# A mixture of experts on one core: a row buffer for each expert, all fetches ahead of the scatters, the weight split moved beside the router, and a slot table from two digits

### What does this kernel compute?

```python
logits = x @ wr                      # x: 2048 x 128, wr: 128 x 8
probs = softmax(logits)
top1 = argmax(probs);  top2 = argmax(where(m1 > 0, -inf, logits))
loc1 = cumsum(m1) - 1;  loc2 = cumsum(m2) - 1 + m1.sum(0)
m1 = m1 * (loc1 < C);  m2 = m2 * (loc2 < C)          # C = 512 slots per expert
t1, t2 = (probs * m1).sum(-1), (probs * m2).sum(-1)  # then divided by their sum
buf[top1, s1] = x;  buf[top2, s2] = x                # 8 x 512 x 128
h = relu(einsum('ecd,edf->ecf', buf, w1) + b1)       # w1: 8 x 128 x 512
y = (einsum('ecf,efd->ecd', h, w2) + b2) * 0.8       # w2: 8 x 512 x 128
moe = g1 * y[top1, s1] + g2 * y[top2, s2]
out = x + layernorm(x_norm + moe)    # outer residual and norm around the layer
```

### What does the change do?

- Each expert has a row buffer of its own, and GpSimd issues all 32 fetches before the first scatter; the result rows have a ring of four buffers, not two.
- The raw weights of experts 2 to 7 are loaded into buffers that are used later for rows and results. Their split is made in the `experts` block: ScalarE's part after the exponential, GpSimd's part before its fetches. TensorE waits for the low parts.
- The slot table: each column matrix is multiplied by two digits (row in the tile, number of the tile), and one product with 64 columns in fp32r gives both; the one-hot matrices are made by eight wide comparisons and not by 32 small operations. Several temporaries lie in buffers that are used later for something else.
- The results are read back in quarters, not halves.

```diff
 def attention_output(...):            # sync
             for e in range(2, NE):
-                ew.load(sp, a, e, raw[e], w_loaded[e])
+                ew.load(sp, a, e, ew.unsplit(e, er), ew.loaded)
...                                    # gpsimd
-            for e in range(2, NE):
-                pool.wait_ge(w_hi_ready, e - 1)
-                ew.pool_lo(pool, e, raw[e])
...                                    # scalar
-            for e in range(2, NE):
-                w_hi(e)
...
+class ExpertRows:
+    def __init__(self, nc, ctx):
+        sb = lambda name, shape: ctx.enter_context(nc.sbuf_tensor("er_" + name, shape, F32))
+        self.rows = [sb(f"rows{e}", [P, CHUNK, D]) for e in range(NE)]
+        self.back = [sb(f"back{w}", [P, NT, D]) for w in range(2)]
...
+    def unsplit(self, e, er):
+        of = er.rows[2 * e - 4:2 * e - 2] if e < 6 else [er.back[1][:, 8 * e - 48 + 4 * k:8 * e - 44 + 4 * k, :] for k in range(2)]
+        w1, w2 = [t[:, :, :] for t in of]
+        return w1.rearrange("p j d -> p (j d)"), w2
...
 def experts(...):
-    RING = 4
+    AHEAD, Y_RING = 8, 4
...                                    # sync
-            for half in range(2):
-                t = slice(NT // 2 * half, NT // 2 * (half + 1))
+            for q in range(4):
+                t = slice(NT // 4 * q, NT // 4 * (q + 1))
                 for w in range(2):
...                                    # gpsimd
+            for e in range(2, NE):
+                pool.wait_ge(w_hi_ready, e - 1)
+                ew.pool_lo(pool, e, ew.unsplit(e, er)).then_inc(w_lo_ready, 1)
...
             def fetch(e):
-                if e >= RING:
-                    pool.wait_ge(rows_turned, e - RING + 1)
...
             pool.wait_ge(ro.rows_stored, 16)
+            pool.wait_ge(w_lo_ready, NE - 2)
             pool.wait_ge(source_ready, 1)
-            for e in range(RING - 1):
+            for e in range(AHEAD):
                 fetch(e)
             pool.wait_ge(target_ready, 1)
             for e in range(NE):
-                if e + RING - 1 < NE:
-                    fetch(e + RING - 1)
                 scatter(e)
+                if e + AHEAD < NE:
+                    fetch(e + AHEAD)
...                                    # scalar
             act.activation(probs[:, :, :], cand[:, :, :], ACT.Exp).then_inc(exp_ready, 1)
+            act.wait_ge(ew.loaded, 32 * (NE - 2))
+            for e in range(2, NE):
+                ew.scalar_hi(act, e, ew.unsplit(e, er)).then_inc(w_hi_ready, 1)
...                                    # vector
+            link(dve.tensor_scalar(tile_of[:, :], ro.row[:, :], ro.row[:, 0:1], 1.0 / P, ALU.subtract, ALU.mult))
...
-            dve.tensor_tensor(column[:, :, :], over[:, :, 0:n], over[:, :, 1:n + 1], ALU.subtract)\
+            dve.wait_ge(ro.rows_stored, 16)
+            link(dve.tensor_tensor(column[:, :, :], over[:, :, 0:n], over[:, :, 1:n + 1], ALU.subtract))
+            dve.tensor_scalar(digits[:, :, 0, :], column[:, :, :], ro.row[:, 0:1], None, ALU.mult)
+            dve.tensor_tensor(digits[:, :, 1, :], column[:, :, :],
+                              tile_of[:, :].rearrange("p (c o) -> p c o", o=1).to_broadcast([P, 2 * NT, n]), ALU.mult)\
                .then_inc(column_ready, 1)
...
-            for c in range(2 * NT):
-                dve.tensor_scalar(back[c % 2][:, c // 2, :], ro.iota, unit[:, c:c + 1], ro.row[:, c:c + 1],
-                                  ALU.is_equal, ALU.mult).then_inc(unit_ready, 1)
+            for q in range(4):
+                t = slice(NT // 4 * q, NT // 4 * (q + 1))
+                for w in range(2):
+                    of = unit[:, :].rearrange("p (i w o) -> p i w o", w=2, o=1)[:, t, w, :]
+                    dve.tensor_tensor(at_unit[w][:, t, :],
+                                      ro.iota.rearrange("p (o u) -> p o u", o=1).to_broadcast([P, NT // 4, P]),
+                                      of.to_broadcast([P, NT // 4, P]), ALU.is_equal).then_inc(unit_ready, 1)
...
             link(dve.tensor_copy(found[:, :], ps_t[:, 0:n]))
+            link(dve.scalar_tensor_tensor(out=found[:, :], in0=ps_t[:, n:2 * n], scalar=float(P), in1=found[:, :],
+                                          op0=ALU.mult, op1=ALU.add))
...
-                if e >= 2:
-                    dve.wait_ge(y_scattered[e % 2], ROW_LOADS * (e // 2))
-                dve.tensor_copy(y_rows[e % 2][:, :, :].rearrange("p j d -> p (j d)"), ps_b[:, :])\
+                if e >= Y_RING:
+                    dve.wait_ge(y_scattered[e % Y_RING], ROW_LOADS * (e // Y_RING))
+                dve.tensor_copy(y_rows[e % Y_RING][:, :, :].rearrange("p j d -> p (j d)"), ps_b[:, :])\
                    .then_inc(y_rows_ready, 1)
...                                    # tensor
                 pe.wait_ge(h_lo_ready, e + 1)
+                if e >= 2:
+                    pe.wait_ge(w_lo_ready, e - 1)
...
-                pe.wait_ge(unit_ready, c + 1)
-                ins = pe.matmul(ps_t[:, 0:N_SLOT_COL], back[c % 2][:, c // 2, :], column[:, c, :],
+                pe.wait_ge(unit_ready, 2 * (c // 8) + c % 2 + 1)
+                ins = pe.matmul(ps_t[:, 0:2 * N_SLOT_COL], at_unit[c % 2][:, c // 2, :],
+                                digits[:, c, :, :].rearrange("p d n -> p (d n)"),
                                 start=(c == 0), stop=(c == 2 * NT - 1))
```

More of the change, by code:

```diff
@@ L1527, in __init__, with attention_output @@
         self.rows_stored = ctx.enter_context(nc.semaphore("ro_rows_stored"))
-def attention_output(nc, a, z, ho, ew, ro, ident, scr):
+class ExpertRows:
[3 more added lines that the diff above has]
+        self.back = [sb(f"back{w}", [P, NT, D]) for w in range(2)]
+def attention_output(nc, a, z, ho, ew, er, ro, ident, scr):
     with ExitStack() as ctx:
@@ L1546, in attention_output @@
         b2_rows = sb("b2_rows", [NE, P])
-        raw = {e: (sb(f"w1_{e}", [P, FF]), sb(f"w2_{e}", [P, FT, D])) for e in range(2, NE)}
         norm_3 = Norm(nc, sb, sem, "norm_3")
         loaded = sem("loaded")
-        w_loaded = {e: sem(f"w_loaded{e}") for e in range(2, NE)}
-        w_hi_ready = sem("w_hi_ready")
         chain_d = sem("chain")
@@ L1583, in _ @@
             pool.memset(wr[:, NE:32], 0.0).then_inc(wr_zeroed, 1)
-            for e in range(2, NE):
-                pool.wait_ge(w_hi_ready, e - 1)
-                ew.pool_lo(pool, e, raw[e])
         @block.scalar
         def _(act):
-            def w_hi(e):
-                act.wait_ge(w_loaded[e], 32)
-                ew.scalar_hi(act, e, raw[e]).then_inc(w_hi_ready, 1)
             norm_3.scalar_sqrt(act)
@@ L1664, in sb @@
             return ctx.enter_context(nc.sbuf_tensor("ew_" + name, shape, dt))
-        self.raw = [(sb(f"w1_{e}", [P, FF]), sb(f"w2_{e}", [P, FT, D])) for e in range(2)]
+        self.raw = [(sb(f"w1_{e}", [P, FF])[:, :], sb(f"w2_{e}", [P, FT, D])[:, :, :]) for e in range(2)]
         self.hold(ctx, range(2))
+    def unsplit(self, e, er):
+        of = er.rows[2 * e - 4:2 * e - 2] if e < 6 else [er.back[1][:, 8 * e - 48 + 4 * k:8 * e - 44 + 4 * k, :] for k in range(2)]
+        w1, w2 = [t[:, :, :] for t in of]
+        return w1.rearrange("p j d -> p (j d)"), w2
     def hold(self, ctx, experts):
@@ L1673, in hold @@
             self.part[e] = {p: (sb(f"w1_{p}{e}", [P, FF]), sb(f"w2_{p}{e}", [P, FT, D])) for p in W_PARTS}
+        self.loaded = ctx.enter_context(self.nc.semaphore(f"ew_loaded{experts[0]}"))
     def load(self, sp, a, e, raw, loaded):
-        sp.dma_start(raw[0][:, :], a["w1"][e]).then_inc(loaded, 16)
-        sp.dma_start(raw[1][:, :, :], a["w2"].rearrange("e (f p) d -> e p f d", p=P)[e]).then_inc(loaded, 16)
+        sp.dma_start(raw[0], a["w1"][e]).then_inc(loaded, 16)
+        sp.dma_start(raw[1], a["w2"].rearrange("e (f p) d -> e p f d", p=P)[e]).then_inc(loaded, 16)
     def scalar_hi(self, act, e, raw):
         w1, w2 = self.part[e]["hi"]
-        act.activation(w1[:, :], raw[0][:, :], ACT.Copy)
-        return act.activation(w2[:, :, :], raw[1][:, :, :], ACT.Copy)
+        act.activation(w1[:, :], raw[0], ACT.Copy)
+        return act.activation(w2[:, :, :], raw[1], ACT.Copy)
     def pool_lo(self, pool, e, raw):
@@ L1686, in pool_lo, with experts @@
             hi, lo = self.part[e]["hi"][k][all_of], self.part[e]["lo"][k][all_of]
-            ins = pool.tensor_tensor(lo, raw[k][all_of], hi.bitcast(F32), ALU.subtract)
+            ins = pool.tensor_tensor(lo, raw[k], hi.bitcast(F32), ALU.subtract)
         return ins
-def experts(nc, a, x1, z, ew, ro, ident, scr, out):
-    RING = 4
+def experts(nc, a, x1, z, ew, er, ro, ident, scr, out):
+    AHEAD, Y_RING = 8, 4
     with ExitStack() as ctx:
@@ L1706, in experts @@
         ps_b = ctx.enter_context(nc.psum_tensor("ps_b", [P, BANK], F32))
-        rows = [sb(f"rows{b}", [P, CHUNK, D]) for b in range(RING)]
+        rows, back = er.rows, er.back
         full = sb("full", [P, BANK])
```

(80 more changed lines are left out.)

### What does the profiler show before the change?

How to read it: one execution, slowest core, us unless ns; L and a number is a source line. 1 busy time by engine, 2 the same in 40 slices (tenths; PEclk the granted TensorE clock), 3 DMA queues, 4 the chain that set the end, 5 groups by cost and what they waited for, 6 DMA issues and landing times. The chain is left out here.

```text
span 1184.2 us, 16444 instructions
## 1 busy us (share of the span) xinstructions
PE 950.1 (80%) x5629; PEld 490.6 (41%) x5629; DVE 894.5 (76%) x1294; ACT 742.2 (63%) x1372; POOL 264.8 (22%) x551
## 2 busy tenths in 40 slices
PE   4889994497999999999999999999999732565250
PEld 2579893242333333333333333333333232444240
DVE  5876667486899999999999999999999346342226
ACT  4742522566788888888888888888888730253221
POOL 1400000166431111112211111111111132433450
PEclk9989998698999999999999999999999975577675
DMA  6122030132121122122122122212211250110214
GB/s 149 71 64 87 10 65 10 41 143 74 18 46 34 39 50 49 37 51 49 43 48 55 34 49 50 52 28 41 49 14 16 27 155 0 32 22 23 31 36 106
DMA packets 74411, 59.18 MB, mean 50 GB/s; under 512 B 50063, under 2 KB 66615, under 8 KB 71735
## 3 DMA queue, kind: packets, MB, share of 16 engines
q1 hardware_dynamic: 69020, 52.74, 18.4%
q0 software_dynamic: 2080, 4.20, 1.6%
q10 hardware_dynamic: 3228, 1.18, 0.5%
HBM read 33.58 MB, written 10.49 MB: 37 GB/s over the span
## 5 line engine op out<-in xcount | busy, mean ns | idle before, releaser
L1374 DVE TENSOR_REDUCE at_maxes<-ps_m 128x1 f32<-128x1024 f32 x512 | 603.8, 1210 | 47.1 <-PE ps_m L1452 42.0
L1329 ACT ACTIVATE at_prob<-ps_s 128x512 f32<-128x512 f32 x1008 | 520.8, 605 | 113.0 <-PE ps_s L1437 112.9
L1452 PE MATMUL ps_m<-so_k,so_q 64*128 64x512 f32 x1024 | 408.9, 467 | 5.1 <-DVEq L1406 4.2
L1437 PE MATMUL ps_s<-so_q,so_k 64*128 64x512 f32 x1008 | 369.5, 446 | 26.9 <-ACT at_prob L1329 11.3
L1437 PEld LDWEIGHTS ps_s<-so_q,so_k 64*128 64x128 f32 x1008 | 167.7, 185 | 322.3 <-ACT at_prob L1329 296.9
L1468 PE MATMUL ps_o<-at_prob,so_v 128*32 128x512 f32 x2048 | 274.3, 608 | 0.0
L1452 PEld LDWEIGHTS ps_m<-so_k,so_q 64*128 64x128 f32 x1024 | 170.1, 185 | 49.6 <-DVE at_maxes L1374 29.7
L1251 POOL TENSOR_TENSOR so_neg_parts<-at_neg,at_zeros 128x4 fp32r<-128x4 f32 x64 | 13.0, 203 | 510.1 <-DVE at_neg L1380 510.1
L1468 PEld LDWEIGHTS ps_o<-at_prob,so_v 128*32 128x32 f32 x2048 | 40.3, 108 | 65.1 <-ACT at_prob L1329 44.6
L1840 ACT ACTIVATE ex_h_hi<-ps_t,ro_be,ro_g 128x512 fp32r<-128x512 f32 x8 | 6.3, 788 | 77.4 <-PE ps_t L2036 77.4
L1394 DVE RECIPROCAL at_den<-at_whole 64x64 f32<-64x64 f32 x64 | 35.1, 548 | 21.2 <-POOL at_whole L1260 19.4
(11 more groups left out here) (314 smaller groups left out, 1136.2 us busy)
## 6 DMA issues: line engine op xcount, KB each, us to landing
at_groups<-at_o_out SPq DMA_DIRECT2D x256, 32.0 KB, 2.1
so_k<-scr_k SPq DMA_DIRECT2D x30, 256.0 KB
so_q<-scr_q SPq DMA_DIRECT2D x60, 128.0 KB
so_q<-at_neg_T SPq DMA_DIRECT2D x256, 1.0 KB
ao_w<-in_L_ffn_w_dram SPq DMA_DIRECT2D x12, 256.0 KB, 5.8
hy_m_fwd<-in_c_fwd_dram SPq DMA_DIRECT2D x1, 2112.0 KB, 8.2
hy_m_inv_i<-in_c_inv_dram SPq DMA_DIRECT2D x1, 2112.0 KB, 8.1
hy_spec_re<-hy_spec_re SPq DMA_DIRECT2D x2, 1056.0 KB, 7.1
```

Source lines behind the costliest of these rows:

```text
L1329: act.activation(prob[n % 3][:, BANK * j:BANK * (j + 1)], score_bank(n * CHUNK + j), ACT.Exp)\
L1374: dve.tensor_reduce(maxes[:, t % NT, half:half + 1], ps_m[:, half, :], AX.X, ALU.max).then_inc(max_done, 1)
L1437: pe.matmul(score_bank(at), k_op[b][0:TILE_ROWS, P * k:P * (k + 1)], q_op[b][0:TILE_ROWS, BANK * c:BANK * (c + 1)], start=True, stop=True)\
L1452: ins = pe.matmul(ps_m[:, c // 2, BANK * (c % 2):BANK * (c % 2 + 1)], q_op[h % G][rows, P * i:P * (i + 1)], k_op[h % G][rows, BANK * c:BAN ...
```

### What were the times without the change?

| | us |
|---|---|
| Time, median of 3 (1181.5 to 1185.53) | 1184.61 |
| Profiled execution: its own time | 1186.01 |
| Profiled execution: span of the trace | 1184.2 |
| TensorE busy | 950.1 (80%) |
| VectorE busy | 894.5 (76%) |
| ScalarE busy | 742.2 (63%) |
| GpSimd busy | 264.8 (22%) |

### What was predicted before the run?

Bounds: GpSimd's low halves of six experts' weights before the router, and fetches queued behind scatters. 1184.6 - 12.7 (split) - 5 (slot table) - 38.5 (experts) - 1 (quartered reads) = 1127.4; predicted 1128 us, range 1117 to 1142.

### What happened to the run time?

Change in run time: -4.8%.

The changed kernel takes 1127.28 us (median of 4, 1126.52 to 1129.53) against 1185.07 us before (median of 4): a ratio of 0.952, 95% interval 0.9495 to 0.9545, so 4.8% faster. The profiled execution took 1129.53 us, with a span of 1127.7 us.

The account below looks back on a forecast made before the run.

Parts of the forecast that it names:

- main cause: Experts: from the fourth on, row fetches stand in GpSimd's queue behind an earlier expert's scatter; removing that gains 38.5 us.
- the weight split's 12.7: Stage before the experts: with the split moved beside the router, the stage ends some 12.7 us earlier.
- the experts: Fourth to eighth expert's use of rows: 75.7 us becomes 37.2, a gain of 38.5 us.
- the end: After the experts: last three follow one another as before; quartered reads of the result gain about 1 us.
- the slot table: 64 matmul passes, 13.85 us, become 32 single-pass products behind eight wide comparisons, about 6 us; gain about 5.
- The way to end slower that the prediction had named: Experts: traffic and low TensorE clock set the late pace, all eight at 19.8 us, about 1203 us; chance of slower 0.02.
- The pace of an expert: Experts with rows at hand: 8.56 us measured before, taken as 9.3 because TensorE has more to do per expert.
- The other part of the step: Beside the router: GpSimd needs about 15 us plus a start of 3, router about 28, so fetches should not wait.
- The two digit passes: Slot table: two more VectorE passes of 1,024 elements at 1.23 us each, set against the gain.

### Why was the prediction right in its total, and where a step of it missed?

The forecast was 1128 us, and the kernel takes 1127.3. It was right in its main cause, but that the total fits within 1 us is luck. Of the 57.2 us that the forecast added up, the weight split's 12.7 came to 1.0. Against these 11.7 us stand 5.1 more from the experts (43.6 and not 38.5), 3.0 more at the end, and 3.7 us in stages that the change does not touch; the slot table gave 1.0 less.

**The main cause held: the order of GpSimd's queue.** Before, the fetch of the fifth expert's rows and of all later ones stood behind a scatter; that scatter waited for a result that TensorE makes only after it has turned the rows fetched last. So each expert paid one full turn, 18.7 to 21.3 us from one turning of rows to the next. One such turn, in the changed kernel with the old order put back: turning 1.1 us, second product 3.6, turning back 0.45, copy 0.7, four scatters 5.4, four fetches 3.8, landing 3.1, with the gaps about 18.5 us. With all fetches first, the stretch from the fourth expert's use of its rows to the eighth's fell from 75.7 to 32.1 us: 43.6 of the 56.5 us by which the whole span fell. With the old order alone put back, on eight row buffers and four result buffers, that stretch took 75.6 us again and the kernel 1175.55 us, 48 us above the changed kernel. From the first fetch to the end its trace has 165.0 us, against 119.3 with the change and 167.1 before. So the order is the cause; the own buffers only make it possible.

**Most of it was lead, and most of the rest was GpSimd's own issue time.** With four experts fetched ahead in place of three, and gathers and scatters still mixed, the kernel took 1134.56 us and the stretch 40.9 us. There GpSimd needs 10.2 to 11.3 us for an expert's eight transfers, more than the 8.04 us of the other engines, and one gather that the chain waits for landed after 5.0 us and not 2.6. With everything fetched first, GpSimd issues fetches for 41 us from 1008.4 on. The first result was ready at 1045.0, and its scatter began only at 1049.7, but the scatters caught up: from the third expert on they waited for results. The way to end slower that the prediction had named, traffic and a low TensorE clock setting the late pace, is refuted: with the old order the granted clock of the stretch was 0.70 to 0.71, with the fetches first it was 1.00, and with gathers and scatters mixed but one expert more of lead most of the loss was gone.

**The pace of an expert was mis-sized, in the cautious direction.** The prediction took 9.3 us per expert, from a measured 8.56 and on the ground that TensorE has more to do, and a gain of 38.5 us. It measured 8.04 us and 43.6 us. The 8.56 was the mean of two unequal experts in the kernel before:

```profile
1036.21 1.66 PE ps_h L2027 x3
...
1043.73 0.80 DVE ex_full L1960
...
1045.29 0.97 PE ps_h L2027 x3
```

The first (1034.64 to 1043.73) took 9.09 us at a granted clock of 0.62, with 1.66 us for the three products on the chain; the second (1043.73 to 1051.76) took 8.03 us at a clock of 1.00, with 0.97. So the pace that the changed kernel keeps stood in the old trace. In the changed kernel's stretch the clock was 1.00, three products took 0.98 us, and TensorE, busy for 26.67 of 32.14 us, waited 1.3 to 1.4 us in each expert for VectorE; the loop through ScalarE and VectorE set the pace.

**The step that failed: moving the weight split beside the router was counted as free, worth 12.7 us.** The wait before the router did go: 13.04 us of idle time became 0.30, 11.6 us gained to the router's first operation. But GpSimd's twelve subtractions then ran beside nineteen short VectorE operations. Seven with two inputs in SBUF took 0.91 to 1.25 us and not 0.29, an eighth 1.37 and not 0.28, and four copies of 16 to 128 columns 1.12 to 1.17 us and not 0.17 to 0.23. The router's part up to the counts went from 8.5 to 19.1 us: 10.6 of the 11.6 us were given back. With the split put back in the stage before, the kernel took 1130.91 us, only 3.6 us more (1.3 to 2.5 in the traces up to the first fetch), and not the 12.7 the prediction implies. With GpSimd's part merely started after the counts it took 1123.65 us, and the early operations were at 0.29 and 0.17 us again; from the router's first operation to the first fetch that saved 3.6 us. The other part of the step held: the fetches did not wait for the split, as GpSimd had been idle for 22 us when the first one was issued.

Which operations are hit fits a statement of the Trainium skill, page "SBUF — State Buffer", section "Who interferes with whom": a VectorE instruction with two SBUF inputs contends with a GpSimd instruction that reads SBUF, one with at most one SBUF input outside the two-port modes does not, and the one that comes second is blocked until the other has finished. The traces agree in the main: reductions stayed at 0.29 us beside the subtractions; with GpSimd's part started later, operations with one input in PSUM stayed at 0.42 us, and one with both in SBUF went from 0.42 to 0.86 us. Three with both inputs in SBUF that came right behind a copy were not slowed (0.34 to 0.39 us). The same section of the Trainium skill counts copies among the operations that can take the shared ports; the 16-column copy, at 1.12 us, agrees. That it is the port lock itself is the Trainium skill's account; the runs show that it is GpSimd's subtractions, and which operations they slow.

**The slot table was right in kind and a little too high.** Forecast about 5 us, measured 4.0: the products went from 13.85 to 6.84 us on the chain, and 1.30 us of the eight wide comparisons lie ahead of them, 8.1 us together where the estimate for both was 6. The two digit passes cost 0.75 + 1.13 us, less than the 2.5 allowed.

**The end gained 4.0 us where about 1 was forecast:** 2.5 us from the eighth expert's rows to the last landing, and 1.5 us from there to the end. The 2.5 us lie between the use of those rows and the next copy of results, 10.45 us before at a granted clock of 0.84, and 7.94 us after at 1.00; the scatters behind it took the same time. Reading the results back in quarters shows in the chain: the wait for the rows read back ended 6.5 us after the last landing and not 5.9, but only one quarter was then left to combine before the first half's statistics, 2.3 us and not 4.4.

**3.7 us of the difference lie ahead of everything the change touches.** The first addition after attention came at 952.4 us before and 948.7 after; with the edits tried here it came anywhere from 947.0 to 951.5, in code that none of them alters. This part is not explained, and it can't be credited to the change; without it the parts that the change touches gained 52.8 us, where 57.2 were forecast.

### What carries over to other kernels?

When one queue issues both loads and stores, follow the loop: if a load stands behind a store that needs a result which is made only after an earlier load, each round costs the sum of all latencies. One round more of lead took most of that away here (75.6 to 40.9 us for four experts), and putting all loads first also used the queue's time before there was anything to store. Before work is moved to a moment when its engine is idle, look at what the neighbour on the critical path does then: beside GpSimd's subtractions 10.6 us were lost where VectorE ran a chain of short operations with two inputs in SBUF and small copies, and 6.9 us where it ran fewer and longer ones; reductions and operations that read PSUM lost nothing. When a pace is taken from rows, look at each round and its clock, not only at the mean. And check a forecast by its terms: this one hit the total within 1 us with one term off by more than 11 us.

### What did the runs show of the hardware that was not expected?

- A VectorE copy of 128 x 16 numbers beside GpSimd's subtractions took 1.12 us and not 0.17, while GpSimd's own operations went only from 1.23 us each (14.71 / 12) to 1.27 us (10.18 / 8), and to 1.40 (5.61 / 4) for the last four. A short VectorE operation that is hit pays 0.6 to 1.1 us, up to most of a GpSimd operation's length. Of the four two-input operations that came right behind a copy, three were not slowed (0.39 us at 128 x 240, before 0.40) and the last was (1.37 us at 128 x 128, before 0.28).
- Beside VectorE's long operations, GpSimd's took 1.56 us each (12.44 / 8): there both engines pay.
- The granted clock of TensorE in the same four experts was 0.71 when it waited for rows (30.70 us busy in 75.74), 0.87 with four experts of lead (29.27 us busy in 40.89), and 1.00 when the rows were at hand (26.67 us busy in 32.14).
